# A four-layer graph network on one core: the order in which each engine gets its work

### Which function is being tuned?

```python
h = jnp.maximum(_layernorm(x, axis=-1), 0.0)
x = x + _L0_gnn_ref(h, adj, ...)
h = jnp.maximum(_layernorm(x, axis=-1), 0.0)
x = x + _L1_gnn_ref(h, adj, L1_gnn_W, L1_gnn_a)
h = jnp.maximum(_layernorm(x, axis=-1), 0.0)
x = x + _L2_gnn_ref(h, adj, L2_gnn_W_proj, L2_gnn_W_att, L2_gnn_b_att)
h = jnp.maximum(_layernorm(x, axis=-1), 0.0)
x = x + _L3_gnn_ref(h, adj, L3_gnn_weights, L3_gnn_bias)
...
# _L0_gnn_ref, for each of its L = 3 steps
attn = jax.nn.softmax(scores, axis=-1)
agg = jnp.einsum('bij,bjd->bid', attn, x)
h = layernorm(x + agg, g1[l], beta1[l])
ff = jax.nn.gelu(h @ W1[l] + b1[l], approximate=False) @ W2[l] + b2[l]
x = layernorm(h + ff, g2[l], beta2[l])
...
# _L2_gnn_ref, H = 8 heads
scores = a_src[:, :, :, None] + a_dst[:, :, None, :] + b_att[None, :, None, None]
scores = jax.nn.leaky_relu(scores, negative_slope=NEG_SLOPE)
```

### What does the change do?

New values for the constants, and nothing else: the same instructions with the same operands and semaphores, in another order on each engine.

```diff
-GH_AT = (38, 181, 271, 364)
-GL_AT = (108, 215, 322, 343)
-FF2_AT = (217, 240, 424, 453)
+GH_AT = (73, 180, 303, 348)
+GL_AT = (42, 154, 293, 319)
+FF2_AT = (256, 283, 420, 461)
...
-M_N2, M_N2_RS, M_XN, M_XB, M_X1 = 115, 138, 119, 148, 193
-M_LN0, M_LN0_RS, M_Z0, M_MASK = 9, 7, 142, 276
+M_N2, M_N2_RS, M_XN, M_XB, M_X1 = 75, 138, 79, 167, 153
+M_LN0, M_LN0_RS, M_Z0, M_MASK = 19, 27, 54, 156
...
-M_AGG, M_HP, M_N1_RS, M_HN = 625, 684, 725, 852
+M_AGG, M_HP, M_N1_RS, M_HN = 656, 708, 705, 853
-M_HT, M_HT_COPY, M_HTH, M_HTL = 912, 1028, 1063, 1093
+M_HT, M_HT_COPY, M_HTH, M_HTL = 1007, 1062, 1088, 1072
...
-G2_SUM = (1099, 1251, 1471, 1743)
+G2_SUM = (1108, 1317, 1545, 1659)
...
```

More of the change, by code:

```diff
@@ L30 @@
 MASKED = -1e30
-FF1_AT = (9, 56, 77, 257)
-GELU_AT = (31, 114, 178, 388)
-GH_AT = (38, 181, 271, 364)
-GL_AT = (108, 215, 322, 343)
-FF2_AT = (217, 240, 424, 453)
-M_N2, M_N2_RS, M_XN, M_XB, M_X1 = 115, 138, 119, 148, 193
-M_LN0, M_LN0_RS, M_Z0, M_MASK = 9, 7, 142, 276
-M_SCORES, M_T, M_MAX, M_EXP = 399, 426, 410, 483
-M_ET, M_ET_COPY, M_RECIP = 612, 627, 622
-M_AGG, M_HP, M_N1_RS, M_HN = 625, 684, 725, 852
-M_HT, M_HT_COPY, M_HTH, M_HTL = 912, 1028, 1063, 1093
-COUNT_AT = (12, 90, 245, 254)
-TREE_AT = (209, 362)
@@ L58 @@
[L58 to L70, removed]
-G2_SUM = (1099, 1251, 1471, 1743)
-G2_LEAKY = (1191, 1397, 1505, 1806)
@@ L73 @@
[L73 to L82, removed]
+FF1_AT = (4, 75, 134, 277)
+GELU_AT = (27, 114, 270, 394)
+GH_AT = (73, 180, 303, 348)
+GL_AT = (42, 154, 293, 319)
+FF2_AT = (256, 283, 420, 461)
@@ new lines @@
+M_N2, M_N2_RS, M_XN, M_XB, M_X1 = 75, 138, 79, 167, 153
+M_LN0, M_LN0_RS, M_Z0, M_MASK = 19, 27, 54, 156
+M_SCORES, M_T, M_MAX, M_EXP = 396, 425, 436, 479
+M_ET, M_ET_COPY, M_RECIP = 535, 579, 496
+M_AGG, M_HP, M_N1_RS, M_HN = 656, 708, 705, 853
+M_HT, M_HT_COPY, M_HTH, M_HTL = 1007, 1062, 1088, 1072
+COUNT_AT = (44, 53, 269, 276)
+TREE_AT = (225, 338)
+N_AT = (201, 751, 2239)
+N_RS = (235, 824, 2212)
+N_Z = (266, 842, 2265)
+N_ZT = (291, 934, 2277)
+N_ZT_COPY = (263, 952, 2357)
+G1_V = (313, 324, 347, 374)
@@ new lines @@
+G1_V_COPY = (367, 379, 385, 421)
+G1_SCORES, G1_T, G1_MAX, G1_EXP = 416, 446, 440, 464
+G1_ET, G1_ET_COPY, G1_RECIP, G1_AGG, G1_ELU_EXP, G1_ELU = 505, 509, 548, 654, 684, 724
+G2_V = (940, 965, 973, 983)
+G2_V_COPY = (952, 961, 986, 1018)
+G2_BT, G2_BT_COPY = 1052, 1029
+G2_SUM = (1108, 1317, 1545, 1659)
+G2_LEAKY = (1188, 1434, 1568, 1714)
+G2_MAX = (1248, 1440, 1574, 1877)
+G2_EXP = (1308, 1512, 1630, 1924)
+G2_ET = (1361, 1500, 1850, 2025)
+G2_ET_COPY = (1397, 1609, 1883, 2029)
+G2_AGG = (1467, 1644, 1931, 2068)
@@ L84 @@
+G2_AGG_COPY = (1517, 1692, 2021, 2096)
+G2_BACK, G2_X3 = 2093, 2169
+G3_CNT, G3_CNT_COPY, G3_RES = 2212, 2152, 2373
+G3_OUT = (2335, 2348, 2377, 2394)
+G3_SUM = (2388, 2395)
 PIECES_AT = (60, 260)
```

### What does the profiler show before the change?

The page is one execution under the profiler, slowest core; times in us unless marked ns, Lnnn a source line. Parts: engine busy times, 40 slices in busy tenths (PEclk is TensorE's granted clock), DMA queues, the critical chain, the costliest instruction groups (busy, mean ns, idle before and its releaser), DMA issues.

```text
span 2320.9 us, 45286 instructions
## 1 busy us (share of the span) xinstructions
PE 1999.9 (86%) x14964; PEld 1806.0 (78%) x14980; DVE 1872.8 (81%) x5746; ACT 1432.2 (62%) x3691; POOL 1137.6 (49%) x1229
## 2 busy tenths in 40 slices
PE   1899899988999889988899989998899988999756
PEld 0899788878888778887788878887888878888643
DVE  6866988878888787888878888888888889788764
ACT  1555575745768466675657657574676847576353
POOL 2556554455455554555454555545544555444400
PEclk9999999999999899999999989999999999999865
DMA  4201010110001101010101101011000111001011
GB/s 128 73 1 38 6 42 19 50 37 23 24 19 54 32 32 33 24 38 29 43 19 33 51 7 42 19 49 37 23 24 19 54 33 45 19 29 33 23 37 37
DMA packets 75901, 79.98 MB, mean 34 GB/s; under 512 B 10850, under 2 KB 66180, under 8 KB 75652
## 3 DMA queue, kind: packets, MB, share of 16 engines
q1 hardware_dynamic: 65472, 73.68, 9.8%
q10 hardware_dynamic: 10180, 3.20, 0.6%
HBM read 68.21 MB, written 8.65 MB: 33 GB/s over the span
## 4 chain that ended last, share of the span: by engine, by line
PE 41%; DVE 32%; ACT 10%; issue 9%; POOL 4%; DMA 2%; ACTq 1%; DVEq 0%; POOLq 0%
PE ps L1474 9%; PE ps L1447 9%; DVE u L1114 6%; PE ps L1300 5%; DVE st L947 4%; PE ps L1366 4%; PE ps L1428 3%; DVE z L959 3%; PE ps L1387 2%; PE ps L1465 2%; PE ps L1315 2%; ACT u L898 2%; POOL rstd L691 2%; DVE u L1051 2%; PE ps L1429 2%
## 5 line engine op out<-in xcount | busy, mean ns | idle before, releaser
L738 POOL TENSOR_TENSOR gl<-gf,gh 128x512 fp32r<-128x512 f32 x384 | 544.3, 1417 | 402.8 <-DVE gh L1290 402.7
L926 ACT ACTIVATE gf<-ps,b1T 128x256 f32<-128x256 f32 x768 | 320.0, 475 | 222.9 <-PE ps L1447 217.4
L1447 PE MATMUL ps<-hTh,W1h 128*128 128x256 f32 x1536 | 321.9, 291 | 11.7 <-issue 11.7
L1447 PE MATMUL ps<-hTh,W1l 128*128 128x256 f32 x1536 | 311.1, 284 | 0.0
L1447 PE MATMUL ps<-hTl,W1h 128*128 128x256 f32 x1536 | 310.9, 284 | 0.0
L1474 PE MATMUL ps<-W2h,gh 128*128 128x258 f32 x1536 | 276.6, 302 | 11.6 <-DVE gh L1290 10.7
L689 POOL TENSOR_TENSOR ve<-mv,epsG 128x2 f32<-128x2 f32 (+1 forms) x269 | 90.2, 335 | 388.8 <-DVE mv L953 387.8
L1290 DVE CAST gh<-gf 128x512 fp32r<-128x512 f32 x384 | 193.2, 503 | 100.6 <-ACT gf L926 99.7
L1474 PE MATMUL ps<-W2h,gl 128*128 128x258 f32 x1536 | 252.8, 287 | 17.4 <-POOL gl L738 16.3
L1447 PEld LDWEIGHTS ps<-hTh,W1h 128*128 128x128 f32 x1536 | 238.9, 191 | 13.0 <-issue 12.9
L1474 PE MATMUL ps<-W2l,gh 128*128 128x258 f32 x1536 | 248.8, 284 | 0.0
(11 more groups left out here) (229 smaller groups left out, 4458.2 us busy)
## 6 DMA issues: line engine op xcount, KB each, us to landing
u<-target_rows SPq DMA_DIRECT2D x60, 512.0 KB, 3.9
xc<-in_x_dram SPq DMA_DIRECT2D x64, 128.0 KB, 3.3
xt<-in_x_dram SPq DMA_DIRECT2D x16, 512.0 KB, 4.5
out_dram<-V SPq DMA_DIRECT2D x15, 512.0 KB, 3.2
u<-in_L_gnn_W_dram SPq DMA_DIRECT2D x12, 512.0 KB, 3.8
adjM<-in_adj_dram SPq DMA_DIRECT2D x32, 128.0 KB, 2.2
adjT<-in_adj_dram SPq DMA_DIRECT2D x15, 256.0 KB, 4.1
xc<-target_rows SPq DMA_DIRECT2D x4, 512.0 KB, 3.7
```

What stands on the lines that cost most here:

```text
L738: pool.tensor_tensor(gl[:, (FP * o + p) % NS, :], gf[:, (FP * o + p) % NG, :], gh[:, (FP * o + p) % NS, :].bitcast(F32), ALU.subtract).the ...
L926: i = act.activation(gf[:, (FP * o + p) % NG, c * CM:(c + 1) * CM], ps[:, FF1 + p % 2, c * CM:(c + 1) * CM], ACT.Gelu, bias=b1T[:, l, 2 * ...
L1447: ins = pe.matmul(ps[:, FF1 + p % 2, c % 2 * CM:(c % 2 + 1) * CM], w[:, l, k, c * P:(c + 1) * P], v[s][:, k, :], start=(i == 0 and k == 0) ...
```

### What were the times without the change?

| | |
|---|---|
| time, median of 3 runs | 2319.27 us (2317.61 to 2319.91) |
| the profiled execution: time, span | 2322.88 us, 2320.9 us |
| busy over the span | PE 86%, DVE 81%, ACT 62%, POOL 49% |
| busy in 500 to 1700 us | PE 1068.76, DVE 999.95, ACT 776.56, POOL 624.04 of 1200 us |
| granted TensorE clock, mean | 0.953 |

### What was predicted before the run?

No engine was taken as full; a chain of waits between TensorE and VectorE bounds the kernel. Of 90 us of VectorE (61 normalisation, 30 sums) a third counted: 2319 less 30 gives 2289 us, range 2255 to 2330.

### What happened to the run time?

Faster: a run takes 2.9% less time than it did.

The kernel after takes 2251.86 us (median of 4 runs, 2249.86 to 2254.18) against 2318.44 us for the one before, measured beside it: a ratio of 0.9714, with a 95% interval of 0.9698 to 0.9731, or 66.6 us less.

A forecast was written before the change was run, and what follows sets the result against it.

The forecast's parts named there:

- The mechanism: VectorE's wh normalisations and eight-head sums, slowed beside GpSimd's low part, move out of its way, saving some 90 us of VectorE.
- The sizes per operation: On VectorE: wh normalisation up to 0.64 us in each of 96 segments, some 61 us; sums some 30 us.
- a third of VectorE's saving "on the chain": Of 90 us saved on VectorE, a third was taken to lie on the chain of waits: 30 us less.
- The rival: VectorE's first rounding waits behind normalisations; 1.3 us reaching TensorE in half the slots gives about 2350 us; chance of slower 0.22.

### Why was the prediction wrong?

**The mechanism was right, and it is the main cause.** The prediction said that two kinds of operations of VectorE, the normalisation of `wh` (a pair of 128x256 for each segment) and the eight-head sums, are held up where GpSimd's low part, a subtraction of 128x512, runs beside them, and that the new order takes them out of its way. That contention accounts for some 42 of the 67 us, the other 25 us are the order's own: with the low part replaced by a power of six elements that keeps GpSimd for as long, the old order takes 2270.3 us instead of 2318.4 and the new one 2245.4 instead of 2251.9, so the two are 24.8 us apart where they were 66.6. With the normalisations and three sums put back behind the operations that start a low part (the roundings of the GELU's output), in the otherwise new order, the kernel takes 2296.3 us, 44 of the 67 us more; but there 94 of the 96 pairs run beside a subtraction of GpSimd, more than before the change. In the kernel before 66 of the 96 pairs do, and take 1.60 us in the mean, the other 30 take 0.74; after, 14 do. In a typical pair of 1.70 us the first operation takes 0.40 us, and the second 1.38: it ends 0.15 us behind the low part.

The Trainium skill, in "SBUF — State Buffer", section "Who interferes with whom", says that VectorE shares one pair of SBUF ports with GpSimd as a lock for the whole instruction, which copies, casts and scalar operations in their fast modes take, and operations with two SBUF inputs against GpSimd's reads. The traces agree for the subtraction: a scaling of four elements took 1.27 us or more in the seven cases in which it began just behind the start of a low part, and ended with it, where it took 182 ns in the mean after the change; and the addition of the aggregate, which has one input in PSUM, takes 479 ns beside a subtraction of GpSimd and 475 without one. They do not agree for the power of six elements: a pair of normalisations took 0.73 us also where the power was running already, so there VectorE was not locked out for the whole instruction, and the measurement decides.

**The sizes per operation were near.** Expected were 61 us of VectorE for the normalisation and 30 for the sums; they gave 51 and 38. The first was too high because an undisturbed operation was priced by a pair's merged length, 0.365 us, while the mean durations of the rows overlap: measured in the same way an undisturbed one has some 408 ns. The same holds for a sum, priced at 277 ns where it has 344; its saving came out larger all the same, as of the 480 sums 56 met a subtraction of GpSimd before, at 1.12 us each in the mean, and 14 after. Left out were gains that came with the rest, above all those of the tail's normalisation of `z` (14.5 us), the four-element scaling (9.8) and the roundings (6.5). In all VectorE's busy time fell by 114 us where 90 were expected.

**The step that failed is the sum of one term: a third of VectorE's saving "on the chain", and nothing for the moves on TensorE and ScalarE,** though the diff has them. The measured gain is 67 us where 30 were forecast (and 3 us beyond the range, which ended at 2255). The third was worked out from no row, so it was luck that it came near where no queue was reordered: with the small operation in place of the low part and the old order, VectorE was busy for 137 us less and the time fell by 48 us, a share of 0.35. But it is no constant. With VectorE's new order alone, VectorE was busy for 130 us less and the kernel took 2322.9 us, nothing gained; in the whole change 114 us less went with 67 us, a share of 0.58. A third of 114 us is 38 us, and with the 25 us of the order's own that makes 63 of the 67; this sum is an estimate, as no run shows that the two simply add. The order pays only as a whole: with the new order of the three other engines alone the kernel took 2329.0 us, with that of VectorE and TensorE 2276.4 us, and with ScalarE's too 2235.5 us.

**The rival was seen where the other engines stay.** It said that the first rounding now waits behind the normalisations, and that this reaches TensorE. With VectorE's order alone the GELUs, which need the buffer that a low part frees, waited 33.2 us for low parts instead of 3.8, and the roundings 151.7 us for GELUs instead of 99.7; the time did not fall, though VectorE's saving was nearly that which gave 48 us in the old order. So by an estimate from these two kernels VectorE's new places cost some 50 us as long as the other engines keep theirs. By which wait is not shown: moving the GELU and the exp without TensorE's order took the GELUs' wait down to 8.8 us, but the kernel then took 2346.3 us, and the roundings waited 259.5 us for the GELUs. In the whole change ScalarE's third GELU stands behind the attention's copies, the GELUs' wait is 7.0 us, and the rival's 2350 us did not come.

**What stays open.** Which of TensorE's operations has to move (the transposes of the attention's weights, of the normalised rows, or the products of the feed-forward) was not taken apart, nor was the contention taken away with VectorE's order alone. Nor is it known why the kernel without GpSimd's new order is faster still by 16 us at the medians.

### What carries over to other kernels?

A short operation that shows a mean far above its quiet neighbours is waiting, not working (here four elements took 836 ns in the mean, and 182 after the change): look at what GpSimd does at that moment, and give VectorE work on PSUM beside GpSimd's two-input passes. But the order of the engines' queues was one decision here: moving the operations of VectorE alone freed it of 130 us and only turned the time into waits, until TensorE and ScalarE, which feed it and feed on it, were moved as well. So test the halves apart before giving either the credit, take the contention away without reordering to see what it is worth by itself, and don't take a fixed share of saved busy time as the gain.

### What did the runs show of the hardware that was not expected?

In these kernels contention with GpSimd depends on what its operation touches, not on how long it runs: beside a subtraction of 512 elements (1.29 us in the median) a pair of normalisations took 1.60 us in the mean, and beside a power of six elements of about the same length (1.33 us in the median) the pair took 0.73 us in the mean of 81 overlaps, as undisturbed.
